# Scores contracted over 32 rows into half of four banks, with the last bank's shift on ScalarE

### What is the reference?

```python
# x: (32, 256, 128); 16 heads of 8; 8 segments of 32 tokens
q = split_heads(x @ Wq, 16); kv = split_heads(x @ Wkv, 16)     # keys are also the values
q = rotary(q) * 8 ** -0.5;   kv = rotary(kv)
# segment 0 attends to itself, every other one to the segment before it and itself, causally
attn = softmax(mask(q_segment @ kv_window.T))                   # 32 x 64 for each head and segment
out = merge_heads(attn @ kv_window) @ Wo + bo                   # Wo0, bo0 for segment 0
x = layernorm(x + out)
e = argmax(x @ wr + br)                                         # one of 8 experts for each token
x = layernorm(x + gelu(x @ w1[e] + b1[e]) @ w2[e] + b2[e])      # 128 -> 512 -> 128
```

### What was edited?

Each unit now uses one half (256 columns) of each of the four banks: bank `quarter` holds four heads, even units lie in the lower half and odd units in the upper half. `k_own` has four copies instead of eight, and a score product contracts over 32 rows (the four heads of a quarter). The masks take four products of half the width. VectorE shifts the 12 heads of the first three banks, and ScalarE the four heads of the last one, head by head, with the negative maximum as bias. As both units share every bank, waits are added: masks wait for the previous unit's maximum and for both shifts, a shift waits for the next unit's scores, and a maximum waits for ScalarE's shift of the unit before it. VectorE takes the maximum of k+1 directly after the shift of k, and the swap of halves moves behind the residual. ScalarE's shift comes first in its step, and its `k_own` copies move to two in each step.

```diff
--- before.py
+++ after.py
@@ -19,6 +19,8 @@
 WIN = 2 * SEG
 HALF = HEADS // 2
 PAIRS = HEADS // 2
+QUARTER = HEADS // 4
+ON_VECTOR = HEADS - QUARTER
 VALS = HD + 1
 SIDE = PAIRS * VALS
 UNITS = BATCHES * SEQ // P
@@ -62,7 +64,7 @@
     return at
 
 
-NF = _layout(CF, [("cos", SEQ), ("sin", SEQ), ("ident", P), ("centre", P), ("own8", HALF), ("tok", ROWS),
+NF = _layout(CF, [("cos", SEQ), ("sin", SEQ), ("ident", P), ("centre", P), ("own4", QUARTER), ("tok", ROWS),
                   ("rev", 8), ("first", 8), ("part", 1), ("half", 1), ("upto", 64), ("before", 64), ("tile", TILES)])
 NB = _layout(CB, [("ident", P), ("mask", 2 * WIN), ("below", P), ("ones", P)])
 
@@ -86,7 +88,7 @@
     put(f, CF, "cos", np.cos(angle)[:, d].T)
 
     put(f, CF, "sin", (np.sin(angle)[:, d] * np.where(d < HD // 2, 1.0, -1.0)[None, :]).T)
-    put(f, CF, "own8", (p[:, None] // HD % HALF == np.arange(HALF)[None]))
+    put(f, CF, "own4", (p[:, None] // HD % QUARTER == np.arange(QUARTER)[None]))
 
     put(f, CF, "tok", p[:, None] + P * np.arange(ROWS)[None])
     put(f, CF, "rev", 8.0 - np.arange(8)[None])
@@ -151,7 +153,7 @@
         by_cos, by_sin = sb("by_cos", [P, 2, SEQ]), sb("by_sin", [P, 2, SEQ])
         qT = sb("qT", [P, 2, SEQ])
         k_pad = sb("k_pad", [P, 2, SEG + SEQ])
-        k_own = sb("k_own", [P, 2, HALF, SEG + SEQ])
+        k_own = sb("k_own", [P, 2, QUARTER, SEG + SEQ])
         v_rows = sb("v_rows", [P, 2, 2, 2 * SIDE])
         v_own = sb("v_own", [P, 2, 8, 2, SIDE])
         neg_max = sb("neg_max", [P, 2, HEADS])
@@ -207,8 +209,8 @@
         edge_out = sem("edge_out")
         v_rows_out, v_loaded = [sem(f"v_rows_out{i}") for i in range(2)], [sem(f"v_loaded{i}") for i in range(2)]
         x_bias_ready = sem("x_bias_ready")
-        scores_made, max_ready, shifted, scores_turned, prob_ready = (
-            sem(n) for n in ("scores_made", "max_ready", "shifted", "scores_turned", "prob_ready"))
+        scores_made, max_ready, shifted, shifted_last, scores_turned, prob_ready = (
+            sem(n) for n in ("scores_made", "max_ready", "shifted", "shifted_last", "scores_turned", "prob_ready"))
         values_made, inverse_ready, attn_ready, attn_turned, turned_ready, out_made = (
             sem(n) for n in ("values_made", "inverse_ready", "attn_ready", "attn_turned", "turned_ready", "out_made"))
         resid_ready, stats_ready, mv_ready, veps_ready, rstd_ready, row_ready = (
@@ -370,12 +372,15 @@
 
             def masks(u):
                 c = u % 2
+                if u >= 1:
+                    pe.wait_ge(max_ready, u)
                 if u >= 2:
                     pe.wait_ge(shifted, u - 1)
-                for half in range(2):
-                    by_head = S[:, 2 * c + half].rearrange("p (h k) -> p h k", k=WIN)
+                    pe.wait_ge(shifted_last, u - 1)
+                for quarter in range(4):
+                    by_head = S[:, quarter, QUARTER * WIN * c:QUARTER * WIN * (c + 1)].rearrange("p (h k) -> p h k", k=WIN)
                     lo = SEG if c else 0
-                    pe.matmul(by_head[:, :, lo:WIN], ident_b, mask[:, c, lo:WIN].unsqueeze(1).to_broadcast([P, HALF, WIN - lo]),
+                    pe.matmul(by_head[:, :, lo:WIN], ident_b, mask[:, c, lo:WIN].unsqueeze(1).to_broadcast([P, QUARTER, WIN - lo]),
                               start=True, stop=False, skip_group_check=True)
 
             def scores(u):
@@ -385,15 +390,18 @@
                     pe.wait_ge(k_own_ready, b + 1)
                 for q4 in range(4):
                     s = 4 * c + q4
-                    for half in range(2):
-                        rows = slice(64 * half, 64 * half + 64)
-                        mm = pe.matmul(S[SEG * q4:SEG * q4 + SEG, 2 * c + half], qT[rows, b % 2, SEG * s:SEG * s + SEG],
+                    for quarter in range(4):
+                        rows = slice(32 * quarter, 32 * quarter + 32)
+                        mm = pe.matmul(S[SEG * q4:SEG * q4 + SEG, quarter, QUARTER * WIN * c:QUARTER * WIN * (c + 1)],
+                                       qT[rows, b % 2, SEG * s:SEG * s + SEG],
                                        k_own[rows, b % 2, :, SEG * s:SEG * s + WIN], start=False, stop=True, skip_group_check=True)
                 mm.then_inc(scores_made, 1)
 
             def turn_scores(u, half):
                 if half == 0:
                     pe.wait_ge(shifted, u + 1)
+                else:
+                    pe.wait_ge(shifted_last, u + 1)
                 if u >= 1:
                     pe.wait_ge(prob_ready, 2 * u + half - 1)
                 for i in range(4):
@@ -567,18 +575,25 @@
                 flat = by_sin[:, :, :].rearrange("p a n -> p (a n)")
                 dve.stream_shuffle(flat, flat, [i ^ (HD // 2) for i in range(32)]).then_inc(turned_half, 1)
 
-            def both(u):
-                return S[:, 2 * (u % 2):2 * (u % 2) + 2].rearrange("p a (h k) -> p (a h) k", k=WIN)
+            def quarters(u, n):
+                return S[:, 0:n, QUARTER * WIN * (u % 2):QUARTER * WIN * (u % 2 + 1)].rearrange("p a (h k) -> p a h k", k=WIN)
+
+            def by_quarter(a):
+                return a.rearrange("p (a h) -> p a h", h=QUARTER)
 
             def maximum(u):
                 dve.wait_ge(scores_made, u + 1)
-                dve.tensor_reduce(neg_max[:, u % 2], both(u), AX.X, ALU.max, negate=True).then_inc(max_ready, 1)
+                if u >= 1:
+                    dve.wait_ge(shifted_last, u)
+                dve.tensor_reduce(by_quarter(neg_max[:, u % 2]), quarters(u, 4), AX.X, ALU.max, negate=True).then_inc(max_ready, 1)
 
             def shift(u):
                 dve.wait_ge(max_ready, u + 1)
+                dve.wait_ge(scores_made, min(u + 2, UNITS))
                 if u >= 2:
                     dve.wait_ge(scores_turned, 2 * (u - 1))
-                dve.tensor_tensor(below_max[:, u % 2], both(u), neg_max[:, u % 2].unsqueeze(2).to_broadcast([P, HEADS, WIN]),
+                dve.tensor_tensor(below_max[:, u % 2, 0:ON_VECTOR].rearrange("p (a h) k -> p a h k", h=QUARTER), quarters(u, 3),
+                                  by_quarter(neg_max[:, u % 2, 0:ON_VECTOR]).unsqueeze(3).to_broadcast([P, 3, QUARTER, WIN]),
                                   ALU.add).then_inc(shifted, 1)
 
             def summed():
@@ -856,16 +871,16 @@
                 if g0 is not None:
                     pick_places(g0)
                 shift(k)
+                if k + 1 < UNITS:
+                    maximum(k + 1)
                 if g2 is not None:
                     scale_score(g2)
                 if g0 is not None:
                     sum_places(g0)
+                if k >= 1:
+                    add_residual(k - 1)
                 if k % 2 == 0 and (k + 4) // 2 < BATCHES:
                     swap_halves((k + 4) // 2)
-                if k % 2 and k + 1 < UNITS:
-                    maximum(k + 1)
-                if k >= 1:
-                    add_residual(k - 1)
                 if g2 is not None:
                     add_score(g2)
                 if k >= 1:
@@ -874,8 +889,6 @@
                     top_score(g2)
                 if k >= UNITS - 2:
                     copy_rows(k - (UNITS - 2), k % 2)
-                if k % 2 == 0:
-                    maximum(k + 1)
                 if k == 4 * FULL_GROUPS + 7:
                     full_tiles()
                 if k % 2 and (k + 5) // 2 < BATCHES:
@@ -942,14 +955,24 @@
                 act.activation(prob_t[:, u % 2, 4 * half:4 * half + 4].rearrange("p n q -> p (n q)"), T[:, half], ACT.Exp,
                                scale=SCALE).then_inc(prob_ready, 1)
 
+            def shift_last(u):
+                act.wait_ge(max_ready, u + 1)
+                act.wait_ge(scores_made, min(u + 2, UNITS))
+                if u >= 2:
+                    act.wait_ge(scores_turned, 2 * (u - 1))
+                for h in range(ON_VECTOR, HEADS):
+                    at = QUARTER * WIN * (u % 2) + WIN * (h - ON_VECTOR)
+                    ins = act.activation(below_max[:, u % 2, h], S[:, 3, at:at + WIN], ACT.Identity, bias=neg_max[:, u % 2, h:h + 1])
+                ins.then_inc(shifted_last, 1)
+
             def spread_k(b, lo, hi):
                 if lo == 0:
                     act.wait_ge(k_ready, b + 1)
                     if b >= 2:
                         act.wait_ge(scores_made, 2 * b - 2)
                 for h in range(lo, hi):
-                    ins = act.activation(k_own[:, b % 2, h, SEG:], k_pad[:, b % 2, SEG:], ACT.Identity, scale=cfs("own8")[:, h:h + 1])
-                if hi == HALF:
+                    ins = act.activation(k_own[:, b % 2, h, SEG:], k_pad[:, b % 2, SEG:], ACT.Identity, scale=cfs("own4")[:, h:h + 1])
+                if hi == QUARTER:
                     ins.then_inc(k_own_ready, 1)
 
             def copy_v(b):
@@ -994,9 +1017,9 @@
             act.wait_ge(setup_dve, 3)
             act.activation(prob_t[:, 0, 0, 0:1], k_pad[:, 0, 0:1], ACT.Exp)
```

(11 more changed lines are left out.)

### What does the profiler show before the change?

The page is one execution under the profiler, slowest core; times in us unless marked ns, Lnnn a source line. Parts: engine busy times, 40 slices in busy tenths (PEclk is TensorE's granted clock), DMA queues, the critical chain, the costliest instruction groups (busy, mean ns, idle before and its releaser), DMA issues.

```text
span 487.3 us, 21953 instructions
## 1 busy us (share of the span) xinstructions
PE 445.3 (91%) x7770; PEld 331.1 (68%) x7771; DVE 407.0 (84%) x1426; ACT 284.3 (58%) x823; POOL 336.6 (69%) x460
## 2 busy tenths in 40 slices
PE   3799999999999999999999999669999999999990
PEld 2356565666656566566565656449999999999980
DVE  5489999999999999999999999764778867777771
ACT  3556766666676676676667667226555655655640
POOL 2434577787877878877887877445777877677773
PEclk9989999999999999999999999788999999999996
DMA  7623333433343334334334333247888988888810
GB/s 200 179 69 71 85 87 87 97 97 90 79 113 82 89 91 101 89 91 106 81 81 106 95 85 81 65 118 198 259 213 255 259 266 236 237 226 238 237 41 0
DMA packets 85470, 64.36 MB, mean 132 GB/s; under 512 B 41506, under 2 KB 73060, under 8 KB 85376
## 3 DMA queue, kind: packets, MB, share of 16 engines
q1 hardware_dynamic: 68736, 28.45, 24.8%
q10 hardware_dynamic: 12288, 26.05, 19.5%
q0 software_dynamic: 4352, 8.60, 4.9%
HBM read 49.18 MB, written 14.34 MB: 130 GB/s over the span
## 4 chain that ended last, share of the span: by engine, by line
PE 63%; ACT 14%; DMA 6%; DVE 6%; issue 5%; SPq 3%; POOL 1%; POOLq 0%; ACTq 0%; DVEq 0%
PE T L485 13%; PE S L475 12%; ACT k_own L951 10%; PE T L400 9%; PE S L390 6%; PE M L358 5%; PE M L414 5%; ACT prob_t L942 3%; PE M L448 3%; PE M L449 3%; PE S L378 2%; PE M L445 2%; DMA k_rows<-v_rows 2%; DMA k_rows<-v_own 2%; PE M L422 2%
## 5 line engine op out<-in xcount | busy, mean ns | idle before, releaser
L976 ACT ACTIVATE hidT<-S,w_tile 128x128 f32<-128x128 f32 x284 | 81.2, 368 | 57.9 <-PE S L475 55.7
L951 ACT ACTIVATE k_own<-k_pad,cf_sb 128x256 f32<-128x256 f32 x256 | 108.7, 503 | 2.4 <-POOL k_pad L1063 2.3
L942 ACT ACTIVATE prob_t<-T 128x512 f32<-128x512 f32 x128 | 69.7, 595 | 52.3 <-PE T L400 52.2
L1123 POOL DMA_INDIRECT out<-done_rows,token_i x71 | 71.5, 1007 | 19.8 <-issue 16.9
L575 DVE TENSOR_REDUCE neg_max<-S 128x16 f32<-128x1024 f32 x64 | 77.6, 1213 | 2.7 <-PE S L390 2.7
L1076 POOL TENSOR_TENSOR rstd<-veps,cf_sb 128x1 f32<-128x1 f32 x64 | 36.3, 567 | 61.4 <-DVE veps L615 61.0
L1090 POOL DMA_INDIRECT routed_rows<-row,place_i x64 | 68.9, 1076 | 14.1 <-issue 10.9
L485 PE MATMUL T<-w_sb,hidT 128*128 x568 | 76.4, 277 | 1.9 <-issue 1.0
L581 DVE TENSOR_TENSOR below_max<-S,neg_max 128x1024 f32<-128x1024 f32 x64 | 77.7, 1214 | 0.1
L475 PE MATMUL S<-rowsT,w_tile 128*128 128x128 f32 x568 | 77.0, 279 | 0.0
L390 PE MATMUL S<-k_own,qT 64*32 64x512 f32 x1024 | 71.4, 615 | 0.0
(11 more groups left out here) (120 smaller groups left out, 707.2 us busy)
## 6 DMA issues: line engine op xcount, KB each, us to landing
w_tile<-w_with_b ACTq DMA_DIRECT2D x71, 322.0 KB, 4.0
v_own<-k_rows SPq DMA_DIRECT2D x128, 72.0 KB, 2.4
rows_in<-routed_rows SPq DMA_DIRECT2D x71, 66.0 KB
k_rows<-v_rows SPq DMA_DIRECT2D x32, 144.0 KB, 2.8
xT<-x_turned SPq DMA_DIRECT2D x32, 128.0 KB, 3.1
x_in<-in_x SPq DMA_DIRECT2D x32, 128.0 KB, 3.6
out<-done_rows,token_i POOLq DMA_INDIRECT x71, 3.8
routed_rows<-row,place_i POOLq DMA_INDIRECT x64, 2.7
```

Of the source, the lines that this page charges most:

```text
L942: act.activation(prob_t[:, u % 2, 4 * half:4 * half + 4].rearrange("p n q -> p (n q)"), T[:, half], ACT.Exp, scale=SCALE).then_inc(prob_re ...
L951: ins = act.activation(k_own[:, b % 2, h, SEG:], k_pad[:, b % 2, SEG:], ACT.Identity, scale=cfs("own8")[:, h:h + 1])
L976: ins = act.activation(hidT[:, j % 2, c * P:(c + 1) * P], S[:, j % 2, c * P:(c + 1) * P], ACT.Gelu, bias=w1_tile[:, j % W1_RING, FF + c:FF ...
L1123: nc.gpsimd.indirect_dma_start(out=out_rows, out_offset=bass.IndirectOffsetOnAxis(ap=token_i[:, j:j + 1], axis=0), in_=done_rows[:, j], in ...
```

### How fast was the old version?

| what | value |
|---|---|
| median of 3 runs | 486.62 us (484.63 to 488.03) |
| the profiled execution's own time | 489.53 us |
| its span | 487.3 us |
| PE, DVE, ACT, POOL busy over the span | 445.3, 407.0, 284.3, 336.6 us |
| granted clock of TensorE, 50 to 300 us | 1.00 |
| granted clock, 300 to 340 us | 0.83 |
| PE, DVE, ACT, POOL busy, 340 to 355 us (of 15) | 14.09, 10.51, 8.02, 11.34 us |

### What happened to the run time?

The kernel now needs 4.8% more time.

The changed kernel takes 509.51 us (median of 4 runs, 507.44 to 510.64) against 486.65 us: a ratio of 1.048 (1.044 to 1.052). It is 22.9 us slower, where 488 us and a range up to 503 were predicted. The profiled executions have spans of 508.5 us (changed) and 487.3 us (before), 21.2 us apart. The profiled execution of the kernel before was a slow one, 489.53 us where its timed runs took 484.63 to 488.03, so the traces differ by less than the medians.

A forecast was written before the change was run, and what follows sets the result against it. The prediction took a loop through TensorE, ScalarE's shifts and the copy, 4.6 to 4.7 us a unit, as the bound. With routing that gave +6 us, less about 3 at the start and perhaps 2 of slack: 488 us, range 471 to 503.

The forecast's parts named there:

- The loop: Attention stage: scores end, ScalarE shifts 0.9, copy 0.26, output to scores end about 3.3, hand-overs 0.15; 4.6 to 4.7 us.
- 0.1 to 0.2 us more for routing: Attention stage, one unit in four: seven operations of about 0.19 us delay VectorE's divide, turn and projection; added per unit.
- ScalarE's four shifts: ScalarE, attention stage: four small shifts gained per unit, estimated at 0.9 us together from overlapping 0.29 us copies.
- the estimated 0.55: TensorE's score products per unit: 0.55 us instead of 1.02 if all 32-row pieces run side by side, saving about 0.5.
- The waiting of the shift for the scores: Attention stage, shared banks: shift of unit k and ScalarE's part wait for scores of k+1; no separate size given.
- The start: Start of the kernel: about 3 us less, because ScalarE makes eight spreads fewer there.
- +6: Attention stage: the loop and the routing delay together add 6 us over 64 units.
- another -2 for slack: Total time: perhaps another 2 us less, from slack that the prediction had counted as lost.
- The rival (VectorE stays the limit, 470 us): Attention stage: small shifts take 0.7 us, VectorE limits at about 4.45 us a unit, ending at 470 us; no own chance.

### Why was the prediction wrong?

The main cause of the 22.9 us: the change buys its cheaper instructions with a new order of VectorE's work and with waits between units. Added one after the other, each of the two costs 17 us, while the cheaper instructions give back 10. (From 485.3 us the steps add up to 24.2 us; beside its own 486.65 us the change costs 22.9.) Built up step by step from the kernel before (485.3 to 486.7 us, beside which each kernel ran):

| kernel | us | step |
|---|---|---|
| before, maximum directly behind the shift and swap behind the residual, but the sum of places ahead of the maximum | 496.7 | +11.4 |
| also the sum of places behind the maximum: VectorE's whole new order | 502.3 | +5.6 |
| also the waits of shared banks (shift of k after the scores of k+1, masks of k+2 after the maximum of k+1) | 519.5 | +17.1 |
| also the shared banks, with 32-row scores and four copies of the keys | 509.9 | -9.6 |
| also four heads' shift on ScalarE: the whole change | 509.5 | -0.4 |

Below, a turn of scores is TensorE's transposing of a unit's shifted scores, and a period the time from one unit's first turn to the next one's. The routing operations are the small ones with which VectorE picks the experts of the tokens, for four units at a time. Before, the four kinds of period took 4.95, 4.42, 5.04 and 4.42 us, with the change 5.08, 4.75, 5.67 and 4.75. Against the prediction, point by point:

- **VectorE's order was taken as free. This step failed.** The prediction spoke of the new order nowhere. The order brings VectorE's routing operations beside the two additions with which GpSimd finishes the turned keys and queries of a batch; two of them grow from 0.19 us each to 0.46 and 0.65. In the kernel that keeps two banks for each unit and has only the new order, with the sum of places in its old spot, the period with them is the only one that differs, 5.79 against 5.04 us. These 0.75 us are what the two operations grew by, and in 15 units they come to 11 us. (The measured step is 11.4 us by the medians; in the traces the last unit's turn is 9.0 us later, after a start that was 2.4 us shorter.) The late swap, for which GpSimd's additions wait, is not the sole reason: with the swap and the sum of places in their old spots and only the maximum of every second unit moved, the kernel took 496.5 us. There a different routing operation took 0.69 us instead of 0.18, and the product with the values waited for the residual. The Trainium skill has this behaviour (SBUF — State Buffer, section Who interferes with whom): a VectorE instruction with two SBUF inputs contends with a GpSimd instruction that reads SBUF. By that rule, the trace agrees: the two end 0.04 and 0.05 us after GpSimd's additions.
- **Keeping the two apart did not pay.** With GpSimd's additions moved behind its normalisation in the changed kernel, both routing operations took 0.18 to 0.19 us again and the period with them fell from 5.67 to 4.92 us; yet the kernel only went to 507.4 us, since GpSimd then waited 19.7 us instead of 2.7 for the DMA of earlier rows, and delayed the keys. With VectorE's swap moved behind the two operations instead, a third one took 0.71 us instead of 0.14, and the kernel 507.5 us.
- **The loop was there, but it was compared with the mean unit, and the waits had no price of their own.** The forecast was a loop of 4.6 to 4.7 us a unit, as long as a unit is today (4.68 us), and 0.1 to 0.2 us more for routing: about 19.2 us for four units. The trace shows 20.25. The mean hid that half of the periods took 4.42 us; a loop of 4.7 lengthens these, and the others do not give it back. They went to 4.75 us, which is 0.33 us in 32 units or 10.6 us. The waits alone are enough for this: in the kernel that keeps two banks for each unit and has VectorE's new order, they took these periods from 4.42 to 4.72 us and the two others from 5.36 and 5.80 to 5.57 and 6.11. Where the shifts are made changes how the loss is spread and not its size: with the shared banks and VectorE shifting all heads the periods were 5.34, 4.42, 6.11 and 4.42 us. ScalarE's four shifts were sized well (0.93 against 0.9 us), the score products were not: 0.74 us against the estimated 0.55, so the saving was 0.35 and not 0.5 us. The waiting of the shift for the scores was named but not priced by itself: it starts 0.22 us after them, where it had started 0.44 us before their end. The difference of 1.05 us per four units is some 17 us over the stage.
- **The routing operations were priced right by accident.** The forecast of 0.1 to 0.2 us a unit meant their ordinary length. The period with them is 5.67 against 5.08 us, 0.15 us a unit, but all of that is the collision with GpSimd: without it the period was 4.92 us.
- **The start was forecast 3 us shorter, and became longer.** The second unit's masks wait for the first unit's maximum (1.47 us), the projection behind them runs slower, and the first turn of scores came 3.5 us later (23.59 against 20.06 us). The next period gave 1.8 us of it back, as it had held a wait for the values' DMA before; 1.7 us stayed. The start scatters between kernels: the second turn came at 26.1 to 28.7 us in the four kernels without these waits, and at 28.7 to 30.6 us in the six with them.
- **The sum.** Between the traces, the start grew by 1.7 us, the stage from the second turn to the last by 20.5, and the rest shrank by 1.0: 21.2 us. The forecast had -3, +6 and another -2 for slack, 1 us in all. So some 16 us of the miss lie in the stage and 5 at the start.
- **The rival (VectorE stays the limit, 470 us) did not come.** VectorE's shift fell from 77.7 to 61.1 us, but the two routing operations rose from 6.2 to 16.3 us, and its busy time over the span was 409.7 us after 407.0. It was busy for 46.3 of 50 us; its idle time between 100 and 300 us ends mostly with the product with the values (5.7 us) and with the scores (4.8 us).
- **What held.** The shared banks tie the engines into one loop. With the copy of the turned attention ahead of ScalarE's shifts the kernel took 530.7 us: the maximum then waited for the shifts, and the masks for the maximum. With VectorE shifting all heads it took 509.9 us, so the part that was moved to ScalarE was worth almost nothing: even units gained 0.33 us a unit, and the others lost as much.

What stays open: how the 9.6 us divide between cheaper scores and fewer copies of the keys, and whether the waits would cost 17 us without the new order too, as they were only added on top of it. Shared banks with VectorE's old order, the late swap by itself, and shared banks without the waits were not tried. The Trainium skill (PSUM — Partial Sum Buffer, section PSUM bank collisions raise a hardware error) says that two engines must not use one bank and 32-partition quadrant at the same time, at different addresses either; no run here shows this.

### What carries over to other kernels?

When a change puts two units of a pipeline into the same banks, price first the waits that this forces: which operation used to start before the other engine had finished (here 0.44 us before, 0.22 us after), and run the old kernel with these waits alone. Compare a new loop with the shortest units of today and not with the mean one. Treat a moved instruction in a full engine as a change of its own, and look at what its followers, and the instructions of other engines, will then run beside: here each of three other orders only moved the collision to another operation or paid for its absence with another wait. Engine time saved (here 17 us of shifts and 0.35 us a unit of scores) counts only once the loop of hand-overs is shorter than the busiest engine.

### What did the runs show of the hardware?

- Small VectorE operations (128x32, two inputs in SBUF) that started while a GpSimd addition of 0.73 us was under way ended 0.04 to 0.06 us after it. They took up to 0.72 us instead of 0.14 to 0.20 us, and 1.38 to 1.56 us in four cases, where they waited through both additions; the additions themselves took about 0.73 us in every kernel. In the kernel before, the first of them started only 0.12 to 0.14 us before an addition's end in most cases and took 0.19 us, so there the collision cost almost nothing. Two that started within 0.04 us of an addition's start were not slowed either (0.16 us). Reductions, statistics and operations on PSUM beside the same additions kept their times (the statistics of 0.29 us, the reduction of 0.17 us).
- Sixteen 32-row, 32-column score products of 256 columns took 0.74 us together, where eight 64-row ones of 512 columns took 1.09 us: half the columns in each, but two thirds of the time.
- At the start of the changed kernel TensorE idled 1.47 us for the first maximum, and the projection behind it took 2.08 us, where it had taken 1.13. This goes with the wait: in all six kernels that have it the projection took 1.91 to 2.08 us, also in the one that keeps two banks for each unit, and in the four without it 1.13 to 1.19, though in two of these the score products just ahead were slow instead (1.96 and 1.68 us after 1.09). The granted clock from 12 to 20 us is 1.00 in the traces of the kernel before and the changed one, so the records do not show why.
